# Transform stages one to a slot, projections ahead of the pyramid products, odd copies on ScalarE

## The edit

The spectral stages are placed anew. On TensorE, `conv_early` and `conv_late` become one `conv_slot` with one stage to a slot (two in slot 5), between the turn of older values and the value product; four stages come behind slot 7. The third and fourth pyramid parts and `x2_conv` stand in slots 0 and 1. Both projections stand ahead of both `pyramid_conv` calls. On VectorE, the mirrored sums `even_part` and `odd_part` are made in slots 1 and 2, the two odd copies are gone, and `square_sum` stands ahead of the second `norm2`. On ScalarE the two odd copies are added, `edge_cuts` comes later, and a small Sqrt stands in slot 5. The taps of the depthwise convolution are dealt out anew. In the diff `...` marks what is left out.

```diff
-        SLOT_TAPS = (1, 1, 1, 1, 1, 1, 1, 2, 3, 3, 5)
+        SLOT_TAPS = (1,1,1,1,1,1,1,2,4,5,7)
 # TensorE
-            def conv_early(n, j):
-                if j == 1:
-                    pyramid(n, 4)
-                elif j == 2:
+            def conv_slot(n, j):
+                if j == 2:
                     dft_rows(n)
                 elif j == 3:
+                    turn_spectrum(n)
+                elif j == 4:
                     r_even(n)
                 elif j == 5:
+                    dft_columns(n)
+                    r_odd(n)
+                elif j == 6:
                     inverse_even(n)
-                elif j == 6:
-                    turn_even(n)
                 elif j == 7:
-                    last_even(n)
-            def conv_late(n, j):
-                if j == 0:
-                    pyramid(n, 3)
-                elif j == 1:
-                    x2_conv(n)
-                elif j == 2:
-                    turn_spectrum(n)
-                elif j == 3:
-                    dft_columns(n)
-                elif j == 4:
-                    r_odd(n)
-                elif j == 5:
                     inverse_odd(n)
-                elif j == 6:
-                    turn_odd(n)
 ...
                 for j in range(PAIRS):
-                    conv_early(n, j)
+                    if j == 1:
+                        pyramid(n, 4)
+                        x2_conv(n)
                     if j + 2 < PAIRS:
                         scores(i, j + 2)
                     prob_transposes(i, j, f)
+                    if j == 0:
+                        if late is not None:
+                            ...
+                            out_conv(late)
+                        pyramid(n, 3)
                     if j >= 2:
                         value_turn(i, j - 2)
-                    if j == 0 and late is not None:
-                        ...
-                        out_conv(late)
-                    conv_late(n, j)
-                    if j == 7:
-                        project(i, 0)
+                    conv_slot(n, j)
                     if j == 1:
                         pe.wait_ge(given_sb, 2 * n + 2)
                     values(i, j)
+                turn_even(n)
                 value_turn(i, 6)
+                project(i, 0)
+                turn_odd(n)
+                last_even(n)
+                value_turn(i, 7)
                 last_odd(n)
-                value_turn(i, 7)
+                project(i, 1)
                 pyramid_conv(n, 0)
-                project(i, 1)
                 pyramid_conv(n, 1)
                 n2_transposes(i, 0)
 ...
 # VectorE
-            def inverse_odd_copy(n):
 ...
-            def turn_odd_copy(n):
 ...
                 scaled_input(n)
-                even_part(n)
                 route_logits(n)
                 bias_max(i, 2)
                 route_weights(n)
-                odd_part(n)
                 for j in range(1, PAIRS):
-                    if j in (4, 5):
-                        conv_slot(n, j)
                     scale_values(i, j - 1)
-                    if j in (1, 2) and f is not None:
-                        norm1_stats(f, j - 1)
-                    if j >= 6:
-                        conv_slot(n, j)
                     if j == 1:
-                        mix_input(n)
-                    elif j == 3:
-                        r_even_bias(n)
+                        if f is not None:
+                            norm1_stats(f, 0)
+                            norm1_stats(f, 1)
+                        even_part(n)
                     if j + 2 < PAIRS:
                         bias_max(i, j + 2)
                     if j == 1:
                         sum_edge(n)
                     elif j == 2:
+                        odd_part(n)
+                    elif j == 6:
+                        odd_product(n)
+                        mix_input(n)
+                    elif j == 4:
+                        r_even_bias(n)
+                    elif j == 5:
+                        boosted(n)
+                        even_product(n)
+                    elif j == 7:
                         mix_magnitudes(n)
                     taps(n, range(SLOT_TAPS[j], SLOT_TAPS[j + 1]))
                 scale_values(i, 7)
                 residual_stats(i, 0)
+                taps(n, range(SLOT_TAPS[PAIRS], SLOT_TAPS[PAIRS + 1]))
                 norm2(i, 0)
-                taps(n, range(SLOT_TAPS[PAIRS], SLOT_TAPS[PAIRS + 1]))
                 residual_stats(i, 1)
+                square_sum(n)
                 norm2(i, 1)
-                square_sum(n)
 ...
 # ScalarE
+            def inverse_odd_copy(n):
+                act_.wait_ge(go_sb, 2 * n + 2)
+                for k in range(2):
+                    act_.wait_ge(ao_ps, 2 * n + k + 1)
+                    copy(other_tile(fb, k), tile_rows(bank[4 + k])).then_inc(ao_sb, 1)
+            def turn_odd_copy(n):
+                for k in range(2):
+                    act_.wait_ge(to_ps, 2 * n + k + 1)
+                    copy(half(fd, k), bank[4 + k][:]).then_inc(to_sb, 1)
 ...
+            def conv_slot(n, j):
+                if j == 2:
+                    row_spectrum_copy(n)
+                elif j == 3:
+                    spectrum_turn_copy(n)
+                elif j == 4:
                     first_tap(n)
+                elif j == 6:
                     inverse_even_copy(n)
+                elif j == 7:
+                    inverse_odd_copy(n)
 ...
                 for j in range(PAIRS):
-                    conv_early(n, j)
+                    if j == 1:
+                        given_copy(n)
+                        pyr_copy(n, 1)
+                        x2_copy(n)
+                    elif j == 2:
+                        edge_tanh(n)
                     prob_copy(i, j)
+                    if j == 0:
+                        if late is not None:
+                            out_copy(late)
+                        pyr_copy(n, 0)
                     if j >= 2:
                         value_copy(i, j - 2)
-                    if j == 0 and late is not None:
-                        out_copy(late)
-                    conv_late(n, j)
+                    conv_slot(n, j)
                     if j + 2 < PAIRS:
                         exponent(i, j + 2)
+                    if j == 5:
+                        act_.activation(first_gelu[:], ones[:, 0:1], ACT.Sqrt)
+                turn_even_copy(n)
                 value_copy(i, 6)
-                square_odd(n)
+                turn_odd_copy(n)
                 value_copy(i, 7)
+                square_even(n)
                 deviation2(i, 0)
+                square_odd(n)
                 normalise2(i, 0)
                 deviation2(i, 1)
+                edge_cuts(n)
                 normalise2(i, 1)
 ...
```

More of the change, by code:

```diff
@@ L931, in both @@
                     prob_transposes(i, j, f)
+                    if j == 0:
+                        if late is not None:
+                            pe.wait_ge(z_copied, n + 1)
+                            pe.wait_ge(xs_sb, 2 * n + 1)
+                            out_conv(late)
+                        pyramid(n, 3)
                     if j >= 2:
                         value_turn(i, j - 2)
-                    if j == 0 and late is not None:
-                        pe.wait_ge(z_copied, n + 1)
-                        pe.wait_ge(xs_sb, 2 * n + 1)
-                        out_conv(late)
-                    conv_late(n, j)
-                    if j == 7:
-                        project(i, 0)
+                    conv_slot(n, j)
                     if j == 1:
@@ L1242, in odd_product @@
                     dve.tensor_tensor(fd[:, h], bank[4 + k][:], fb[:, h], ALU.mult).then_inc(go_sb, 1)
-            def inverse_odd_copy(n):
[L1245 to L1249, removed]
-            def turn_odd_copy(n):
-                for k in range(2):
-                    dve.wait_ge(to_ps, 2 * n + k + 1)
-                    dve.tensor_copy(fd[:, HALF * k:HALF * k + HALF], bank[4 + k][:]).then_inc(to_sb, 1)
             def mix_input(n):
@@ L1317, in conv_slot @@
                     odd_product(n)
[L1318 to L1321, removed]
             def swin_rest(i, f):
@@ L1761, in out_copy @@
                                     bias=col("out_b")).then_inc(out_sb, 1)
[L1763 to L1767, removed]
+            def conv_slot(n, j):
[4 more added lines that the diff above has]
+                elif j == 4:
                     first_tap(n)
[L1769 to L1772, removed]
+                elif j == 6:
                     inverse_even_copy(n)
-                elif j == 6:
-                    turn_even_copy(n)
                 elif j == 7:
[L1777 to L1788, removed]
+                    inverse_odd_copy(n)
             def swin_rest(i, f):
@@ L1826, in both @@
                 for j in range(PAIRS):
-                    conv_early(n, j)
+                    if j == 1:
```

(32 more changed lines are left out.)

## The computation

```python
# block 1, per image (tok: 1024 x 128, 16 windows of 64 tokens, 8 heads)
t = windows(ln(tok)); q, k, v = split(t @ qkv_w.T + qkv_b)
p = softmax(q * scale @ k.T + rel_bias)
tok = tok + (p @ v) @ proj_w.T + proj_b
tok = tok + gelu(ln(tok) @ w1.T + b1) @ w2.T + b2
# block 2, per image (x = tok as 128 x 32 x 32)
out0 = gelu(conv1x1(x, in_w, in_b))
x_att = conv1x1(gap(out0), fac_w, fac_b)
x_fca = abs(ifft2(fft2(out0) * x_att))
x_sca = conv1x1(gap(x_fca), conv_w, conv_b) * x_fca
x1, x2 = conv1x1(x_sca, fgm_w1, fgm_b1), conv1x1(x_sca, fgm_w2, fgm_b2)
x_sca = abs(ifft2(x1 * (fft2(x2) * (1 + boost * mask)))) * alpha + x_sca * beta
h_out, v_out = dw3x3(dilated_1x7(out0)), dw3x3(dilated_7x1(out0))
pyr = dw3x3(fuse(concat(grouped_3x3(out0, dil) for dil in (1, 6, 12, 20))))
point = dw11_w * out0 + dw11_b
edge = sigmoid(conv3x3(out0, vis_w, vis_b))          # one channel
cw = softmax(softmax(base) * sigmoid(mlp(gap(out0))))  # five weights
y = x + cw0*(1+edge)*h_out + cw1*(1+edge)*v_out + cw2*(1-0.3*edge)*pyr + cw3*point + cw4*x_sca
return conv1x1(relu(y), out_w, out_b)
```

## Baseline

| | before |
|---|---|
| time, median of 3 | 1525.22 us (1523.16 to 1525.64) |
| the profiled execution: time / span | 1523.85 us / 1521.6 us |
| TensorE matmuls busy | 1365.2 us (90%) |
| VectorE busy | 1275.5 us (84%) |
| ScalarE busy | 919.2 us (60%) |
| GpSimd busy | 404.3 us (27%) |
| mean granted TensorE clock, of full speed | 0.979 |

### One profiled run, no edit

One profiled execution on the slowest core, in us unless ns is written; L12 is line 12 of the kernel. 1 busy time (PEld: TensorE's weight loads), 2 busy tenths in 40 slices (PEclk: granted clock), 3 DMA queues, 4 the chain that ended last, 5 costly groups with the idle time before them and its releaser, 6 DMA issues.

```text
span 1521.6 us, 43439 instructions
## 1 busy us (share of the span) xinstructions
PE 1365.2 (90%) x17328; PEld 812.6 (53%) x17328; DVE 1275.5 (84%) x2376; ACT 919.2 (60%) x1717; POOL 404.3 (27%) x318
## 2 busy tenths in 40 slices
PE   5689899999999999999989899998999999899782
PEld 3346556464655556465564646555564555546360
DVE  4628888998989899898989989898898989898867
ACT  3474755667575566747556575755667575566541
POOL 4014050321505032150503215050330505023050
PEclk9989999999999999999999999999999999999986
DMA  4102012130201213030121302012130201212020
GB/s 164 25 16 77 4 44 63 17 91 16 71 26 46 58 17 91 15 84 11 42 65 17 90 16 64 29 41 67 17 90 16 64 29 34 60 17 77 3 76 14
DMA packets 32622, 70.93 MB, mean 47 GB/s; under 512 B 14116, under 2 KB 17188, under 8 KB 32068
## 3 DMA queue, kind: packets, MB, share of 16 engines
q1 hardware_dynamic: 32452, 68.27, 17.6%
HBM read 22.40 MB, written 9.08 MB: 21 GB/s over the span
## 4 chain that ended last, share of the span: by engine, by line
PE 46%; DVE 29%; DVEq 11%; ACT 8%; issue 5%; DMA 1%; SPq 0%; ACTq 0%
PE bank L628 8%; PE bank L638 7%; DVE row_max L1079 4%; PE bank L500 4%; PE bank L761 3%; PE bank L564 3%; DVE score L1081 3%; PE bank L519 3%; DVEq L1078 3%; PE bank L718 3%; DVE hv L1209 3%; DVE score L1076 2%; PE bank L588 2%; ACT fft L1533 2%; PE bank L793 2%
## 5 line engine op out<-in xcount | busy, mean ns | idle before, releaser
L761 PE MATMUL bank<-act,mats_sb 128*32 128x512 f32 (+15 forms) x2592 | 215.1, 421 | 0.0
L1209 DVE SCALAR_TENSOR_TENSOR hv<-ver,mix,hv 128x1024 f32<-128x1024 f32 x144 | 185.0, 1285 | 11.1 <-issue 0.4
L1917 POOL TENSOR_TENSOR resT<-xT,proj_shift 128x1024 f32<-128x1024 f32 x16 | 37.8, 2360 | 522.0 <-DVE x1T L1101 516.7
L1209 DVE SCALAR_TENSOR_TENSOR hv<-hor,mix,hv 128x1024 f32<-128x1024 f32 x128 | 164.4, 1285 | 11.0
L1937 POOL TENSOR_SCALAR hor<-act,cols_sb 128x1024 f32<-128x1024 f32 x16 | 26.7, 1666 | 486.4 <-ACT act L1620 427.2
L761 PEld LDWEIGHTS bank<-act,mats_sb 128*32 128x32 f32 x2592 | 121.7, 110 | 50.1 <-issue 29.0
L564 PE MATMUL bank<-k_heads,qC 128*64 128x512 f32 x512 | 139.6, 623 | 5.6 <-DMA k_heads<-kC 3.9
L1947 POOL TENSOR_SCALAR axis_part<-act,cols_sb 128x320 f32<-128x320 f32 (+1 forms) x128 | 136.7, 1068 | 21.6 <-issue 21.6
L1574 ACT ACTIVATE score<-score 128x512 f32<-128x512 f32 x128 | 79.4, 631 | 94.9 <-DVE score L1081 94.5
L1579 ACT ACTIVATE probT<-bank 128x512 f32<-128x512 f32 x128 | 77.3, 604 | 96.9 <-PE bank L577 96.8
L1076 DVE TENSOR_TENSOR score<-bank,rel_bias 128x512 f32<-128x512 f32 x128 | 87.2, 682 | 51.9 <-PE bank L564 51.2
(11 more groups left out here) (187 smaller groups left out, 2747.6 us busy)
## 6 DMA issues: line engine op xcount, KB each, us to landing
pyr_stack<-pyr SPq DMA_DIRECT2D x96, 144.2 KB
x_in<-x_dram SPq DMA_DIRECT2D x16, 512.0 KB, 4.9
k_heads<-kC SPq DMA_DIRECT2D x128, 64.0 KB, 2.4
edge<-edge_dram SPq DMA_DIRECT2D x16, 512.0 KB, 4.1
out_dram<-y_out SPq DMA_DIRECT2D x16, 512.0 KB, 3.6
k_heads<-rel_dram SPq DMA_DIRECT2D x2, 1024.0 KB, 12.9
mats_sb<-mats_dram SPq DMA_DIRECT2D x1, 1978.5 KB, 7.4
pyr_stack<-pyr SPq DMA_DIRECT2D x16, 123.2 KB
```

Source lines behind the costliest of these rows:

```text
L761: last = pe.matmul(to, w_pyr[:, d, t], act[:, y0 + dy:y1 + dy, x0 + dx:x1 + dx], start=(t == 4), stop=(t == PYR_ORDER[8]), skip_group_chec ...
L1209: last = dve.scalar_tensor_tensor(hv[:], src, mix[:, a, k:k + 1], hv[:], ALU.mult, ALU.add)
```

## On the chip

Faster: a run takes 2.7% less time than it did.

The changed kernel takes 1483.68 us (1481.57 to 1486.96) against 1524.84 us (1523.16 to 1525.64) before, each the median of four runs: ratio 0.9733, interval 0.9709 to 0.9758, 41 us less.

A forecast was written before the change was run, and what follows sets the result against it. TensorE was taken to bound the kernel almost alone; per iteration 3.4 + 1.0 - 1.0 - 0.7 = 2.7 us go, times 15 is 40 us, giving 1485 us, range 1462 to 1510 us.

The forecast's parts named there:

- TensorE bounds the kernel, at most 5.7 us per iteration can go: Steady paired iteration of 89.8 us: TensorE busy 84.09 us, so at most 5.7 us can go, about 86 us over 15.
- Three waits of 3.4 us go: TensorE's waits at row transform (1.21 us), spectrum turn (1.11) and odd turn (1.12) are hidden, 3.4 us per iteration.
- 1.7 us of new waits come: Per iteration, 1 us behind slot 7, where stage and value copies share ScalarE; 0.7 us in slots 5 to 7, VectorE late.
- 1.0 of the 1.73 us wait for the second normalisation comes back: Last normalised transposes: 5.4 us of products instead of 2.7 cover the normalisation, against a 1.2 us square sum; about 1 us returns.
- 2.7 us per iteration, times 15: Paired iterations: 3.4 + 1.0 - 1.0 - 0.7 = 2.7 us less each, 40 us over all 15.
- The last, unpaired iteration hardly changes: The final image, with no paired iteration, was expected to keep nearly its old time; the forecast gain counts only 15 paired iterations.
- The rival, that ScalarE's copies and the mirrored sums delay the softmax chain: Slots and stages behind slot 7: 1 us more lost per iteration than gained, kernel 1540 us; chance of slower 0.08.

## Looking back

### Why the prediction was right in its total and wrong in several of its steps

The main cause of the outcome, 27 of the 37 us, is the placement of the transform stages, one to a slot and four behind the slots, together with the odd copies on ScalarE. TensorE no longer waits for the copy of a stage just issued. With the stages alone put back in their old slots the kernel took 1557.7 us instead of 1483.7 us, and TensorE's idle time in an iteration at full clock was 8.1 us instead of 3.5 us; up to 1.5 us of the 8.1 came from a table load of ScalarE that stood ahead of the odd copies in that kernel alone, which still leaves 3 us per iteration. Between the two profiled executions, 36.9 us apart, the 15 paired iterations gave 27.1 us and the last, unpaired image 11.5 us for a cause of its own, below; the start took 1.7 us longer.

The parts hang together, so what each costs when undone adds up to more than the gain. The odd copies back on VectorE: 1531.7 us, 0.7% over the kernel before, so all the rest of the change gained nothing without them. The second projection back between the pyramid products: 1520.5 us. The odd copies alone moved to ScalarE in the kernel before: 1529.6 us against 1523.2 us, so slower; they pay only where the new places give ScalarE room. The placement alone, on the kernel before, was not run, and neither were the new dealing of the taps or the small Sqrt in slot 5 by themselves.

Means of the 15 paired iterations of each profiled execution, in us. TensorE does the same matmuls in all of them, so more busy time is a lower clock or, by a few tenths, other overlap.

| kernel | iteration | TensorE idle | TensorE busy | with a mean clock below 1.00, of the first 14 |
|---|---|---|---|---|
| before | 88.5 | 5.5 | 83.0 | 4 |
| changed | 86.7 | 3.6 | 83.1 | 9 |
| changed, stages in the old slots | 91.5 | 7.4 | 84.1 | 10 |
| changed, odd copies on VectorE | 89.5 | 5.1 | 84.4 | 14 |
| changed, projection between the products | 89.1 | 5.1 | 84.0 | 14 |
| changed, mirrored sums ahead of the slots | 86.1 | 3.4 | 82.6 | 6 |
| changed, square sum behind the normalisation | 84.6 | 2.4 | 82.2 | 0 |
| before, odd copies on ScalarE | 89.2 | 6.1 | 83.2 | 5 |

Step by step:

- *TensorE bounds the kernel, at most 5.7 us per iteration can go.* Right: it was idle 5.7 of 89.0 us and is idle 3.5 of 86.5 us after, with 83 us busy in both. (The prediction read the length of its window, 89.8 us with 84.09 busy, as the iteration; the bound is the same.)
- *Three waits of 3.4 us go* (row transform 1.21, spectrum turn 1.11, odd turn 1.12). Right: all three operations start without a wait.
- *1.7 us of new waits come: 1.0 behind slot 7 by ScalarE's copies, 0.7 in slots 5 to 7 by a late VectorE.* The size came out, 0.78 + 0.45 + 0.53 = 1.8 us, by luck; the causes did not. The largest wait is that of the value product in slot 1 for its probability copy, where the prediction had none: `x2_conv` no longer stands between the two. Behind slot 7 TensorE waits 0.53 us, for VectorE and not for a stage copy. The 0.45 us in slot 7 have no releaser in the profile.
- *1.0 of the 1.73 us wait for the second normalisation comes back.* Wrong: 1.69 us stayed. The products between the second projection and the transposes grew by 2.6 us (2.78 to 5.36) as forecast, but so did the chain they hide, from 5.0 us to 7.6 us between the end of that projection and the last transposes. The square sum was charged at its own 1.2 us. Placed ahead of the reciprocal it took 2.3 us beside GpSimd's residual sum and the reciprocal came 1.8 us later behind it. VectorE also came to the second projection 1.1 us late, behind a tap, which was charged at nothing. With the square sum alone put behind the normalisation the wait was 0.5 us and the kernel took 1457.1 us. So the earlier projection was worth its place (37 us), and the square sum gave 27 us back.
- *2.7 us per iteration, times 15.* The undisturbed iterations gave 2.5 us (89.0 to 86.5 us), the mean only 1.8 us (88.5 to 86.7 us), 27 us in all. The prediction had no term for TensorE's clock: in 8 of the first 14 paired iterations after, the iteration lasts 87.8 to 88.1 us instead of 86.4 to 86.7 us; in the stretch behind one such iteration's 1.72 us wait the rows show the clock at half. With the first one, 9 of 14 iterations have a clock below full, against 4 of 14 before, so the drops took back part of the gain.
- *The last, unpaired iteration hardly changes.* Wrong: it gave 11.5 us. Nothing runs beside it, VectorE's chain of taps sets its end, and the two odd copies stood in that chain; with only these moved to ScalarE it took 81.0 instead of 86.7 us, and with only these put back on VectorE in the changed kernel 78.2 instead of 75.2 us. At its start TensorE had also waited 4.6 us for VectorE to finish the image before, now 0.3 us. The copies do not explain that: with them alone moved the wait was still 4.2 us. The new dealing of the taps leaves 11 instead of 13 of them for the time beside the MLP, which fits but was not run alone.
- *The rival, that ScalarE's copies and the mirrored sums delay the softmax chain.* It did not come: the one wait there, 0.8 us in slot 1, finds ScalarE idle ahead of its copy, and it is as long with the sums put back. With the mirrored sums alone put back ahead of the slots the kernel took 1475.8 us, 5 us less by the ratios, so they cost little where they are now.

The total, 1485 us forecast and 1483.7 us measured, came out this close by luck: the loop gave 13 us less than was summed and the last image 11.5 us more.

### What to carry to other kernels

When two streams of work are threaded on one in-order engine, put a piece of the other stream between a stage and the copy that feeds the next one; move the copies to another engine only together with that, as alone it made this kernel slower; and look which slot the move leaves without such a piece (here slot 1, 0.8 us per iteration). Once a chain is hidden behind matmuls, keep everything with slack (here a square sum) off it, and look at what a third engine does in that very stretch. Sum an unpaired first or last pass by itself: its bound can be another engine's chain, as here.

### What the hardware showed that was not expected

**VectorE and GpSimd on SBUF.** The square sum, two SBUF inputs, takes 2.30 us (median of 16) ahead of the reciprocal of the second normalisation and 1.21 us behind it. In one iteration of the changed kernel GpSimd's residual sum ran from 690.87 to 693.27 us; the square sum began at 692.02 us and ended 1.08 us after GpSimd's, as if it had begun only then. With the square sum put behind, a 128x4 operation of VectorE with two SBUF inputs took 0.54 us instead of 0.16 and ended at 767.71 us, GpSimd's at 767.69 us; the reciprocal just ahead of it, with one input, took its usual 0.18 us beside the same sum. The Trainium skill, page "SBUF — State Buffer", section "SBUF: two separate sides", says that a VectorE operation with two SBUF inputs and a GpSimd operation that reads SBUF lock each other out for the whole instruction. The trace agrees.

**TensorE's clock.** Busy time in two stretches of an iteration of the changed kernel; the number behind POOL's is the granted clock.

```profile
694.00:697.00 3.00, 1.28 (x13) 0.88 (x9) 2.73 (x5) 2.28 (x6) 0.00 (x0) 1.00 0.00 0
697.00:700.00 3.00, 3.00 (x5) 1.27 (x5) 2.25 (x6) 2.97 (x6) 0.00 (x0) 0.53 0.02 5
```

Idle for 1.72 us of three, TensorE ran the next three at almost half speed (1.2 instead of 2.4 GHz), which costs 1.4 us; the iteration that follows has the same wait (1.69 us) and keeps its clock. With the square sum behind the normalisation and the wait at 0.5 us, 13 of the first 14 paired iterations lasted 85.1 to 85.5 us and the first 83.4 us, with none of the 1.4 us steps. In the profiled executions that edit took 31 us off the 15 iterations: 18 us of idle time, as the waits of these transposes fell from 31.9 to 14.0 us over the span, and 13 us of TensorE's busy time, which is the clock drops that no longer come. (The time ahead of the first iteration and the last image gave 5 us back.) The Trainium skill, page "TensorE: Matmul & The Clock Gate", section "HAM oscillation — how this bites in real kernels", tells of a matmul kernel that waits for DMA between its stretches of work: the clock falls in each wait, and the stretch behind it starts slow. Here the wait is for ScalarE, and the trace agrees for a part of the iterations only.
